# Two projections placed two logits earlier, and the waits ahead of the attention-value products gathered

## The chip, the cores and the metric

The kernel runs on one core of a Trainium2 chip. The core has five engines that run side by side, each through its own list of instructions, and meet only at semaphores: TensorE (PE, with its weight loads PEld), VectorE (DVE), ScalarE (ACT), GpSimd (POOL) and SyncE (SP, which starts transfers here). The metric is the device time of one execution in microseconds (us).

## The reference

One block of a vision network on 128 images of 384 channels and 14 x 14 pixels (196 positions), all in fp32:

```python
x = x + attention(_gn(x))                     # group norm, 32 groups
# attention:
q, k  = conv1x1_bn(x, qw..), conv1x1_bn(x, kw..)      # 8 heads of 32
v4    = conv1x1_bn(x, vw..)                           # 1024 channels, 8 heads of 128
vl    = depthwise 3x3 of v4, with scale and shift
attn  = q k^T * SCALE + ab[:, BIAS_IDXS]
attn  = einsum('bhij,gh->bgij', attn, th1w) + th1b    # heads mixed
attn  = softmax(attn)
attn  = einsum('bhij,gh->bgij', attn, th2w) + th2b    # heads mixed again
o     = relu(attn @ v + vl)
out   = conv1x1_bn(o, pw..)                           # 1024 -> 384
```

## The kernel before

The images go in 64 pairs; a round `step(t, first, last)` handles pair t, the first and the last outside a loop, the 62 others inside. Each engine has a list written by hand, so the order of the work is the order of the code, and a wait holds up all that stands behind it on its engine. Round t computes for pair t everything up to relu, and for pair t - 1 the output projection.

PE's round in order: two value tiles, four query and key tiles, six more value tiles (each 9 matmuls of 392 columns, since fp32 products are made of three products of high and low parts, `split3`, L320) with four groups of head scores (L376) between them; `project(t, 0)` (24 matmuls); the sums for the group norm; 14 logits (L431), each one matmul that mixes the heads for two image rows; `project(t, 1)` behind logit 4 and `project(t, 2)` behind logit 9; 14 uses of the mixing (L451, seven per image, four small matmuls in four bank halves each); then 8 units of attention times values (L473), two per pair of heads, in turn for the two images.

Between them stand: DVE, which turns each logit into scores with a row minimum (L782, two rows of a logit), makes the reciprocals of the softmax sums (L797 for the first image, behind logit 10; L800 for the second), adds each attention-value unit to the convolution (L822, semaphore `s_add`), and fills in the depthwise convolution. The latter is 64 steps (L737, eight taps of eight channel groups, two groups in turn) that `convs(count)` draws from one iterator at fixed places; `convs(64)` at u = 6 draws what is left, because adds 6 and 7 need the last two groups whole. ACT does the exp of 28 rows (L618, row n needs DVE's score of row n), the centre tap of each channel group (`conv_centre`, L505), the outputs of the projections (`projected`, L548) and the copy of each use of the mixing out of PSUM (L637, `s_mix_sb`), with two copies of the values by heads between (`head_major`, L541). POOL makes the mixing weights from the reciprocals (L891), POOL's part of the copies by heads, and parts of the norm.

The places that hold PE up: logit n from 4 on waits until DVE has scored logit n - 4; use 4 or more of the mixing waits for the copy of the use four before it (`s_mix_sb`, L445), the first four for DVE, and each for exp and for POOL's weights; attention-value unit 0 waits for the seven copies of the first image, unit 1 for all 14 (L467), unit u from 2 on for add u - 2 (L469); the first value tile of a round waits for add 6 of the round before and the second for add 7 (L389), because they write the same two banks of psA.

Of the kernel before, what the change touches and what calls it, by code (L numbers as in the profile page):

```python
# [43 lines left out]
def build(nc, A, out):  # L44
# [4 lines left out]
    with ExitStack() as ctx:  # L49
# [266 lines left out]
        def _(pe):  # L316
# [64 lines left out]
            def step(t, first, last):  # L381

                if first:
                    pe.wait_ge(s_wlo, 1)
                pe.wait_ge(s_xhi, t + 1)
                pe.wait_ge(s_xlo, t + 1)
                for m in range(2):
                    if not first:
                        pe.wait_ge(s_add, 8 * t - 1 + m)  # L389
                    qkv_tile(m, 4 + m).then_inc(s_v_mm, 1)  # L390
                    if first and m == 0:
                        bias_table()
                if first:
                    pe.wait_ge(s_wlo, 2)
                for m in range(4):
                    if m < 2:
                        pe.wait_ge(s_v_sb, VT * t + m + 1)
                    else:
                        pe.wait_ge(s_qk_sb, 4 * t + m - 1)
                    qkv_tile(m, m).then_inc(s_qk_mm, 1)  # L400
                for m in range(2, VT):
                    if m >= 4:
                        pe.wait_ge(s_v_sb, VT * t + m - 1)
                    else:
                        pe.wait_ge(s_qk_sb, 4 * t + m + 1)
                    if first and m == 4:
                        pe.wait_ge(s_wlo, 3)
                    qkv_tile(m, 4 + m).then_inc(s_v_mm, 1)
                    if m < 6:
                        head_scores(t, first, m - 2)  # L410
                if first:
                    pe.wait_ge(s_v_sb, VT)
                else:
                    project(t, 0, True)
                if not last:
                    pe.wait_ge(s_v_sb, VT * (t + 1))
                    pe.wait_ge(s_stat, 4 * (t + 1))
                    group_sums(t + 1)

                for n in range(RES):  # L420
                    img, b0 = n // 7, 2 * (n % 7)
                    if n == 0:
                        pe.wait_ge(s_score_a, 8 * t + 8)
                        pe.wait_ge(s_score_v, 8 * t + 8)
                    if n % 7 == 0:
                        pe.wait_ge(s_moved[2 * img], MOVES * (t + 1))
                    if n % 7 == 3:
                        pe.wait_ge(s_moved[2 * img + 1], MOVES * (t + 1))
                    if n >= 4:
                        pe.wait_ge(s_score, 28 * t + 2 * n - 6)  # L430
                    nc.tensor.matmul(logit_bank(n)[:, 0:2 * PIX], kron1[:, :, :].rearrange("p g i -> p (g i)"),  # L431
                                     by_head[:, img, b0 * PIX:(b0 + 2) * PIX], start=True, stop=True
                                     ).then_inc(s_logit_mm, 1)
                    if n in (4, 9) and not first:
                        if n == 4 and not last:
                            pe.wait_ge(s_gs, t + 2)
                        project(t, (n + 1) // 5, True)

                if first:
                    pe.wait_ge(s_ones_in, 16)  # L440
                for use, (img, n) in enumerate(USES):
                    if use < 4:
                        pe.wait_ge(s_score, 28 * t + 22 + 2 * use)
                    else:
                        pe.wait_ge(s_mix_sb, 14 * t + use - 3)  # L445
                    pe.wait_ge(s_exp, 28 * t + 14 * img + 2 * n + 2)
                    pe.wait_ge(s_mixw, 8 * t + 4 * img + group(2 * n + 1) + 1)
                    bank = mix_bank(use)[:, 0:4 * HP].rearrange("p (j g b i) -> p j g b i", j=2, g=NH, b=2)
                    for jc in range(2):
                        for b in range(2):  # L450
                            mm = nc.tensor.matmul(bank[:, jc, :, b, :],  # L451
                                                  probs[0:HP + 1, img, 2 * n + b, jc * HALF:(jc + 1) * HALF],
                                                  mixw[0:HP + 1, img, 2 * n + b, :].rearrange("p (g i) -> p g i", g=NH),
                                                  start=True, stop=True)
                    mm.then_inc(s_mix_mm, 1)
                if first:
                    pe.wait_ge(s_wplo, VT)
                else:
                    pe.wait_ge(s_pout, 3 * t)
                if not last:  # L460
                    pe.wait_ge(s_gs, t + 2)

                for u in range(8):
                    n, img = divmod(u, 2)
                    if n == 0:
                        pe.wait_ge(s_vt_sb[img], 2 * (t + 1))
                        pe.wait_ge(s_mix_sb, 14 * t + 7 * img + 7)  # L467
                    if u >= 2:
                        pe.wait_ge(s_add, 8 * t + u - 1)  # L469
                    for e in range(2):  # L470
                        g = 2 * n + e
                        for jc in range(2):
                            mm = nc.tensor.matmul(psA[:, u % 2, e * PIX:(e + 1) * PIX],  # L473
                                                  vt[0:HALF, img, jc, g * D:(g + 1) * D], attn[:, img, jc, g, :],
                                                  start=(jc == 0), stop=(jc == 1))
                    mm.then_inc(s_av_mm, 1)
# [6 lines left out]
        def _(act):  # L483
# [13 lines left out]
            def conv_centre(t, first, c):  # L497

                act.wait_ge(s_v_sb, VT * t + c + 1)
                if not first and c % 2 == 0:  # L500
                    act.wait_ge(s_olo, 6 * (t - 1) + c + 2) if c < 6 else act.wait_ge(s_olo_v, 2 * t)
                if c >= VT // 2:
                    act.wait_ge(s_logit_mm, 14 * t + c - 2)
                src = vpad[:, c, PITCH + 1:PITCH + 1 + ACC_ROWS * PITCH].rearrange("p (r w) -> p r w", w=PITCH)
                nc.scalar.activation(acc[:, c, :].rearrange("p (r w) -> p r w", w=RES), src[:, :, 0:RES],  # L505
                                     ACT.Identity, bias=l_t[:, c:c + 1], scale=taps[:, c, 4:5]).then_inc(s_conv0, 1)
# [44 lines left out]
            def step(t, first, last):  # L551
# [53 lines left out]
                if first:  # L605
                    act.wait_ge(s_wp, 16)
                    nc.scalar.copy(wp_hi[:, :, :], stage_p).then_inc(s_wphi, 1)
                if not first:
                    projected(t, 0)
                if not last:  # L610
# [3 lines left out]
                for n in range(2 * RES):  # L614
                    img, b = divmod(n, RES)
                    act.wait_ge(s_score, 28 * t + n + 1)
                    row = keys(img, b)
                    nc.scalar.activation(row, row, ACT.Exp,  # L618
                                         bias=nmax[:, img, b:b + 1], scale=-1.0,
                                         accum_out=rowsum[:, img, b:b + 1]).then_inc(s_exp, 1)  # L620
                    if n in (9, 19):
                        which = 1 if n == 9 else 2
                        conv_centre(t, first, 2 * which + 2)
                        conv_centre(t, first, 2 * which + 3)
                        if not first:
                            projected(t, which)
                for use, (img, n) in enumerate(USES):
                    act.wait_ge(s_mix_mm, 14 * t + use + 1)
                    if use == 0:
# [24 lines left out]
        def _(dve):  # L654
# [85 lines left out]
            def step(t, first, last):  # L740
# [30 lines left out]
                    dve.wait_ge(s_wlo, CT)  # L771
                for u in range(4):
                    score_copies(u)
                    convs(2 if u < 3 else 5)
                turn(0)
                convs(3)
                for n in range(RES):
                    wait_alone(dve, s_logit_mm, 14 * t + n + 1)
                    for r in (2 * n, 2 * n + 1):
# [5 lines left out]
                            in1=bias[:, at_:at_ + PIX].rearrange("p (r w) -> p r w", w=RES),  # L785
                            scale=-1.0, scalar=3.4028234e38, op0=ADD, op1=ALU.min,
                            accum_out=nmax[:, img, b:b + 1]).then_inc(s_score, 1)
                    if n == 4:
                        turn(1)
                        convs(2)  # L790
                    if n == 9:
                        convs(6)
                    if n == 10:
                        dve.wait_ge(s_exp, 28 * t + 14)
                        if not first:
                            dve.wait_ge(s_mixw, 8 * t)
                        nc.vector.reciprocal(rinv[:, 0, :], rowsum[:, 0, :]).then_inc(s_rinv, 1)  # L797
                convs(2)
                dve.wait_ge(s_exp, 28 * t + 28)
                nc.vector.reciprocal(rinv[:, 1, :], rowsum[:, 1, :]).then_inc(s_rinv, 1)  # L800
                convs(20)

                if first:
                    dve.wait_ge(s_wplo, VT)
# [177 lines left out]
```

## Time and profile before

| | |
|---|---|
| time, median of 3 runs | 4413.94 us (4413.38 to 4414.18) |
| the profiled execution | 4413.38 us, of which span 4411.6 us |
| PE busy | 4337.3 us, 98% of the span |
| PEld / DVE / ACT / POOL busy | 88% / 86% / 76% / 37% |
| chain that ended last | PE 76%, issue 13%, DVE 7%, ACT 3% |
| granted PE clock | 0.999 of full speed over the span |

A busy PE isn't PE at its peak: matmuls overlap in the record. Waits are shown with the engine that ended them, and a wait that is only just met shows nowhere; it has to be found from the times of both sides. The times in the timelines are microseconds from the start of the span, all of one round in the middle, 2000.22 to 2068.62.

### The profile page before, as it was taken

How to read it: one execution, taken by the hardware profiler on the slowest of the kernel's cores; microseconds unless marked ns; L12 is line 12 of the kernel's file. 1: busy time of each engine (PE TensorE's matmuls, PEld its weight loads, DVE VectorE, ACT ScalarE, POOL GpSimd, SP SyncE). 2: the span in 40 equal slices, each digit the busy share in tenths (PEclk: the TensorE clock that was granted, in tenths of full speed). 3: DMA queues.
4: the chain of work that ended last, by engine and by line, in shares of the span. 5: the costliest groups of instructions: out<-in, count | busy, mean ns of one | idle time of the engine just before them, and what ended most of it. 6: DMA issues, size and time to landing. Idle time of an engine off the chain costs nothing.

```text
span 4411.6 us, 99947 instructions
## 1 busy us (share of the span) xinstructions
PE 4337.3 (98%) x28802; PEld 3892.7 (88%) x28802; DVE 3798.4 (86%) x9120; ACT 3338.3 (76%) x8252; POOL 1637.9 (37%) x1672
## 2 busy tenths in 40 slices
PE   7999999999999999999999999999999999999999
PEld 6889888888888988989888888898888988989888
DVE  8888888888888888888888888888888888888887
ACT  7777777777777777777777777777777777777776
POOL 3433334333343343333433334333343343333433
PEclk9999999999999999999999999999999999999999
DMA  5554655546546455454554655545546455464553
GB/s 166 158 163 125 173 147 151 168 123 171 148 143 172 129 165 158 130 172 141 158 162 124 175 145 149 171 123 171 152 136 172 133 161 161 127 172 146 154 166 112
DMA packets 448284, 669.84 MB, mean 152 GB/s; under 512 B 23315, under 2 KB 340867, under 8 KB 448261
## 3 DMA queue, kind: packets, MB, share of 16 engines
q1 hardware_dynamic: 448262, 669.57, 52.4%
q8 instruction: 11, 0.18, 0.0%
q14 instruction: 11, 0.09, 0.0%
HBM read 356.15 MB, written 313.33 MB: 152 GB/s over the span
## 4 chain that ended last, share of the span: by engine, by line
PE 76%; issue 13%; DVE 7%; ACT 3%; DVEq 0%; POOL 0%; DMA 0%; ACTq 0%; SPq 0%; POOLq 0%
PE psA L320 48%; PE psA L473 12%; PE psL L431 6%; DVE psC L737 5%; PE psM L431 5%; PE psL L376 5%; ACT probs L618 3%; DVE shared L822 1%; DVE shared L737 1%; DVE probs L782 0%; PE psM L376 0%; DVEq L731 0%; PE psM L451 0%; PE psA L333 0%; DMA qa<-in_wqkv 0%
## 5 line engine op out<-in xcount | busy, mean ns | idle before, releaser
L737 DVE SCALAR_TENSOR_TENSOR psC<-vpad,par,psC 128x406 f32<-128x406 f32 x3072 | 1747.7, 634 | 0.0
L618 ACT ACTIVATE probs<-probs,nmax 112x196 f32<-112x196 f32 x1792 | 795.9, 447 | 104.8 <-DVE nmax L782 104.7
L320 PE MATMUL psA<-x_hi,w_lo 128*128 128x392 f32 x2304 | 824.3, 358 | 5.9 <-DVE x_lo L716 5.9
L320 PE MATMUL psA<-x_hi,w_hi 128*128 128x392 f32 x2304 | 786.4, 341 | 0.0
L320 PE MATMUL psA<-x_lo,w_hi 128*128 128x392 f32 x2304 | 786.3, 341 | 0.0
L473 PE MATMUL psA<-qa,shared 105*128 105x196 f32 x4096 | 707.6, 331 | 37.2 <-DVE shared L822 37.2
L473 PEld LDWEIGHTS psA<-qa,shared 105*128 105x128 f32 x4096 | 675.2, 190 | 56.2 <-DVE shared L822 56.2
L839 POOL TENSOR_TENSOR g_msq<-gs 128x2 f32<-128x2 f32 x63 | 12.3, 196 | 1700.6 <-ACT gs L527 1700.6
L891 POOL TENSOR_TENSOR mixw<-kron,rinv 112x448 f32<-112x448 f32 (+1 forms) x512 | 415.8, 845 | 466.0 <-DVE rinv L797 466.0
L320 PE MATMUL psA<-o_hi,wp_lo 128*128 128x392 f32 x1536 | 562.8, 366 | 0.0
L872 POOL TENSOR_TENSOR o_lo<-shared,o_hi 128x392 fp32r<-128x392 f32 x384 | 355.3, 956 | 452.8 <-ACT shared L513 445.8
L320 PE MATMUL psA<-o_lo,wp_hi 128*128 128x392 f32 x1536 | 523.2, 341 | 0.0
L320 PE MATMUL psA<-o_hi,wp_hi 128*128 128x392 f32 x1536 | 521.5, 340 | 0.0
L320 PEld LDWEIGHTS psA<-x_hi,w_lo 128*128 128x128 f32 x2304 | 433.0, 188 | 71.9 <-ACT vpad L557 49.3
L512 ACT ACTIVATE o_hi<-shared 128x392 fp32r<-128x392 f32 x512 | 269.4, 526 | 270.4 <-DVE shared L822 270.4
L557 ACT ACTIVATE vpad<-psA,par 128x392 f32<-128x392 f32 x512 | 349.0, 682 | 153.8 <-PE psA L320 149.0
L451 PEld LDWEIGHTS psM<-mixw,probs 113*105 113x105 f32 x4096 | 412.8, 171 | 55.1 <-DVE nmax L782 47.2
L451 PE MATMUL psM<-mixw,probs 113*105 113x112 f32 x4096 | 439.4, 260 | 16.0 <-POOL mixw L891 7.3
L737 DVE SCALAR_TENSOR_TENSOR psC<-vpad,par,shared 128x406 f32<-128x406 f32 x512 | 346.0, 698 | 118.3 <-ACT shared L505 116.9
L782 DVE CUSTOM_DVE_ANT_0 probs<-psL,bias 112x196 f32<-112x196 f32 x1024 | 329.5, 360 | 127.0 <-PE psL L431 124.8
L320 PEld LDWEIGHTS psA<-x_lo,w_hi 128*128 128x128 f32 x2304 | 434.8, 189 | 0.3 <-issue 0.3
L320 PEld LDWEIGHTS psA<-x_hi,w_hi 128*128 128x128 f32 x2304 | 432.6, 188 | 0.0
(81 smaller groups left out, 8281.0 us busy)
## 6 DMA issues: line engine op xcount, KB each, us to landing
head_rows<-qa SPq DMA_DIRECT2D x256, 600.2 KB
shared<-head_rows SPq DMA_DIRECT2D x256, 600.2 KB, 5.7
by_key<-qa SPq DMA_DIRECT2D x512, 224.0 KB, 4.4
qa<-by_key SPq DMA_DIRECT2D x128, 448.0 KB, 6.3
qk_room<-by_key SPq DMA_DIRECT2D x128, 448.0 KB, 6.9
xs<-in_x SPq DMA_DIRECT2D x64, 588.0 KB, 3.8
shared<-in_x SPq DMA_DIRECT2D x64, 588.0 KB, 3.8
out<-shared SPq DMA_DIRECT2D x63, 588.0 KB, 3.1
```

Source lines behind the costliest of these rows:

```text
L320: last = nc.tensor.matmul(dst, w, r, start=(begin and n == 0), stop=(end and n == 2))
L376: mm = nc.tensor.matmul(score_bank(r)[0:UNIT, kt * PIX:(kt + 1) * PIX], q[part_, kt, at_:at_ + UNIT], k[part_, kt, img * PIX:(img + 1) * P ...
L431: nc.tensor.matmul(logit_bank(n)[:, 0:2 * PIX], kron1[:, :, :].rearrange("p g i -> p (g i)"), by_head[:, img, b0 * PIX:(b0 + 2) * PIX], st ...
L451: mm = nc.tensor.matmul(bank[:, jc, :, b, :], probs[0:HP + 1, img, 2 * n + b, jc * HALF:(jc + 1) * HALF], mixw[0:HP + 1, img, 2 * n + b, : ...
L473: mm = nc.tensor.matmul(psA[:, u % 2, e * PIX:(e + 1) * PIX], vt[0:HALF, img, jc, g * D:(g + 1) * D], attn[:, img, jc, g, :], start=(jc == ...
L512: nc.scalar.activation(o_hi[:, 2 * n:2 * n + 2, img * PIX:(img + 1) * PIX], a, ACT.Relu).then_inc(s_relu, 1)
L557: nc.scalar.activation(dst[:, :, 0:RES, 0:RES], psA[:, m % 2, 0:COLS].rearrange("p (i r w) -> p i r w", i=2, w=RES), ACT.Identity, bias=qk ...
L618: nc.scalar.activation(row, row, ACT.Exp, bias=nmax[:, img, b:b + 1], scale=-1.0, accum_out=rowsum[:, img, b:b + 1]).then_inc(s_exp, 1)
L737: nc.vector.scalar_tensor_tensor(a if tap == 7 else sums, src, taps[:, c, TAPS[tap]:TAPS[tap] + 1], a if tap == 0 else sums, MUL, ADD).the ...
L782: nc.vector.tensor_tensor_reduce(out=keys(img, b), in0=logit_bank(n)[:, (r % 2) * PIX:(r % 2 + 1) * PIX].rearrange("p (r w) -> p r w", w=RES),
L872: nc.gpsimd.tensor_tensor(o_lo[sl], a, o_hi[sl].bitcast(f32), SUB).then_inc(s_olo, 1)
L891: nc.gpsimd.tensor_tensor(mixw[0:HP, img, b0:b0 + nb, :], k2, rinv[:, img, b0:b0 + nb].unsqueeze(2).broadcast_to([HP, nb, HP]), MUL).then_ ...
```

## The change

On PE the second and third projection move from behind logits 4 and 9 to behind logits 3 and 7, and the waits for the values and for the copies of the mixing, until now taken by units 0 and 1 each for its image, all stand ahead of unit 0. On ACT the outputs of the projections follow rows 7 and 15 instead of 9 and 19, and the four centres, two by two behind rows 9 and 19 until now, come singly behind rows 6, 9, 23 and 25. On DVE the steps of the convolution are drawn in other portions and the second transposition (`turn(1)`) follows logit 3.

```diff
@@ PE
-                    if n in (4, 9) and not first:
-                        if n == 4 and not last:
+                    if n in (3, 7) and not first:
+                        if n == 3 and not last:
                             pe.wait_ge(s_gs, t + 2)
-                        project(t, (n + 1) // 5, True)
+                        project(t, n // 4 + 1, True)
...
+                for img in range(2):
+                    pe.wait_ge(s_vt_sb[img], 2 * (t + 1))
+                pe.wait_ge(s_mix_sb, 14 * t + 14)
                 for u in range(8):
                     n, img = divmod(u, 2)
-                    if n == 0:
-                        pe.wait_ge(s_vt_sb[img], 2 * (t + 1))
-                        pe.wait_ge(s_mix_sb, 14 * t + 7 * img + 7)
                     if u >= 2:
                         pe.wait_ge(s_add, 8 * t + u - 1)
@@ ACT
+                CENTRES = {6: 4, 9: 5, 23: 6, 25: 7}
...
-                    if n in (9, 19):
-                        which = 1 if n == 9 else 2
-                        conv_centre(t, first, 2 * which + 2)
-                        conv_centre(t, first, 2 * which + 3)
-                        if not first:
-                            projected(t, which)
+                    if n in CENTRES:
+                        conv_centre(t, first, CENTRES[n])
+                    if n in (7, 15) and not first:
+                        projected(t, n // 8 + 1)
@@ DVE
                 for u in range(4):
                     score_copies(u)
-                    convs(2 if u < 3 else 5)
+                    convs(2 if u < 3 else 3)
                 turn(0)
                 convs(3)
...
-                    if n == 4:
+                    if n == 3:
                         turn(1)
-                        convs(2)
-                    if n == 9:
-                        convs(6)
+                        convs(3)
+                    if n == 7:
+                        convs(7)
...
-                convs(2)
+                convs(3)
                 dve.wait_ge(s_exp, 28 * t + 28)
                 nc.vector.reciprocal(rinv[:, 1, :], rowsum[:, 1, :]).then_inc(s_rinv, 1)
-                convs(20)
+                convs(17)
```

The lists of POOL and SP stay the same. What stands on ACT between the middle of the exp rows and the first copies of the mixing (psM and psL are the PSUM tiles that logits and mixing share), before:

```order
L618 ACTIVATE probs,rowsum<-probs,nmax 112x14x14 x10
L505 ACTIVATE shared<-vpad,par 128x406 x2
L548 ACTIVATE proj<-psA,par 128x392
L618 ACTIVATE probs,rowsum<-probs,nmax 112x14x14 x8
L637 COPY qa<-psM 105x16x28 x2
```

and in the changed kernel, where the exp has line 620:

```order
L620 ACTIVATE probs,rowsum<-probs,nmax 112x14x14 x6
L548 ACTIVATE proj<-psA,par 128x392
L620 ACTIVATE probs,rowsum<-probs,nmax 112x14x14 x8
L505 ACTIVATE shared<-vpad,par 128x406
L620 ACTIVATE probs,rowsum<-probs,nmax 112x14x14 x2
L505 ACTIVATE shared<-vpad,par 128x406
L620 ACTIVATE probs,rowsum<-probs,nmax 112x14x14 x2
L637 COPY qa<-psM 105x16x28 x2
```

Behind the output of the last projection stand twelve rows and two centres instead of eight rows. On DVE, the end of a round from the fifth add (L822) on, before:

```order
L822 TENSOR_TENSOR shared<-psA,shared 128x2x196
L737 SCALAR_TENSOR_TENSOR shared<-vpad,par,psC 128x406
L822 TENSOR_TENSOR shared<-psA,shared 128x2x196
L737 SCALAR_TENSOR_TENSOR shared<-vpad,par,psC 128x406
L822 TENSOR_TENSOR shared<-psA,shared 128x2x196 x2
L812 TENSOR_TENSOR o_lo<-shared,o_hi 128x2x196 x2
```

and in the changed kernel:

```order
L822 TENSOR_TENSOR shared<-psA,shared 128x2x196
L737 SCALAR_TENSOR_TENSOR psC<-vpad,par,psC 128x406
L822 TENSOR_TENSOR shared<-psA,shared 128x2x196
L737 SCALAR_TENSOR_TENSOR psC<-vpad,par,psC 128x406
L737 SCALAR_TENSOR_TENSOR shared<-vpad,par,psC 128x406 x2
L822 TENSOR_TENSOR shared<-psA,shared 128x2x196 x2
L812 TENSOR_TENSOR o_lo<-shared,o_hi 128x2x196 x2
```

The last two steps of the convolution, which stood one behind each of adds 4 and 5, now both stand ahead of adds 6 and 7. On PE, the first matmuls of the attention-value units, with the semaphores that they wait for, before:

```order
L473 MATMUL psA<-qa,shared 128x196 [waits s_mix_sb,s_vt_sb0,s_pout]
L473 MATMUL psA<-qa,shared 128x196 x3
L473 MATMUL psA<-qa,shared 128x196 [waits s_mix_sb,s_vt_sb1]
L473 MATMUL psA<-qa,shared 128x196 x3
L473 MATMUL psA<-qa,shared 128x196 [waits s_add]
```

and in the changed kernel:

```order
L451 MATMUL psM<-mixw,probs 105x8x14 x3
L473 MATMUL psA<-qa,shared 128x196 [waits s_vt_sb1,s_mix_sb,s_vt_sb0,s_pout]
L473 MATMUL psA<-qa,shared 128x196 x7
L473 MATMUL psA<-qa,shared 128x196 [waits s_add]
L473 MATMUL psA<-qa,shared 128x196 x3
```

Unit 1 has no wait of its own any more; unit 0 waits for all.

## Rows read from the trace of the kernel before

**Rows 1.** Stretches of one round: us, busy of PE, PEld, DVE, ACT, POOL (instructions), PEclk, DMA.
```profile
2000.22:2068.62 68.40, 67.67 (x452) 60.76 (x451) 59.18 (x142) 52.04 (x130) 25.50 (x27) 1.00 0.52 150
...
2046.48:2057.27 10.79, 10.79 (x112) 10.79 (x113) 10.44 (x23) 10.06 (x25) 8.31 (x10) 1.00 0.21 71
...
2057.27:2068.62 11.35, 10.76 (x66) 10.46 (x65) 9.97 (x19) 7.29 (x15) 6.66 (x6) 1.00 0.32 91
```

**Rows 2.** Waits, whole span: engine, what, releaser, total us, times, longest.
```profile
PEld psM L451 <- DVE nmax L782: 47.2, 63, 0.8
...
PE psA L473 <- DVE shared L822: 37.2, 63, 0.6
```

**Rows 3.** Timeline, PE: start, us, engine, line, operation, tiles, count, idle before.
```profile
2031.02 0.82 PE L431 MATMUL psL<-shared,kron 112*112 112x392 f32 x2
...
2035.97 0.82 PE L431 MATMUL psL<-shared,kron 112*112 112x392 f32 x2
...
2043.55 1.48 PE L431 MATMUL psM<-shared,kron 112*112 112x392 f32 x4
...
2046.48 1.75 PE L451 MATMUL psM<-mixw,probs 113*105 113x112 f32 x16
...
2049.61 1.70 PE L451 MATMUL psM<-mixw,probs 113*105 113x112 f32 x16
...
2057.27 2.83 PE L473 MATMUL psA<-qa,shared 105*128 105x196 f32 x16
...
2060.70 0.60 PE L473 MATMUL psA<-qa,shared 105*128 105x196 f32 x2 [0.59 <-DVE shared L822]
...
2068.62 0.48 PE L320 MATMUL psA<-x_hi,w_lo 128*128 128x392 f32 x1
```

**Rows 4.** Timeline, ACT, the same round.
```profile
2029.76 0.46 ACT L618 ACTIVATE probs<-probs,nmax 112x196 f32<-112x196 f32 x1 [0.65 <-DVE nmax L782]
...
2034.20 1.33 ACT L505 ACTIVATE shared<-vpad,par 128x406 f32<-128x406 f32 x2
...
2036.17 0.68 ACT L548 ACTIVATE proj<-psA,par 128x392 f32<-128x392 f32 x1 [0.64 <-PE psA L320]
...
2044.92 0.46 ACT L618 ACTIVATE probs<-probs,nmax 112x196 f32<-112x196 f32 x1 [0.50 <-DVE nmax L782]
...
2048.47 0.94 ACT L637 COPY qa<-psM 105x448 f32<-105x448 f32 x2
...
2050.24 1.05 ACT L541 COPY shared<-qk_room 105x1024 f32<-105x1024 f32 x1
...
2051.18 0.97 ACT L637 COPY qa<-psM 105x448 f32<-105x448 f32 x2
...
2057.47 0.53 ACT L637 COPY qa<-psM 105x448 f32<-105x448 f32 x1 [0.23 <-PE psM L451]
```

**Rows 5.** Timeline, DVE, the same round.
```profile
2044.52 0.36 DVE L782 CUSTOM_DVE_ANT_0 probs<-psM,bias 112x196 f32<-112x196 f32 x1 [0.99 <-PE psM L431]
...
2045.09 0.24 DVE L797 RECIPROCAL rinv<-rowsum 112x14 f32<-112x14 f32 x1
...
2048.76 4.42 DVE L737 SCALAR_TENSOR_TENSOR psC<-vpad,par,psC 128x406 f32<-128x406 f32 x8
...
2060.09 0.55 DVE L822 TENSOR_TENSOR shared<-psA,shared 128x392 f32<-128x392 f32 x1
...
2066.38 0.57 DVE L822 TENSOR_TENSOR shared<-psA,shared 128x392 f32<-128x392 f32 x1 [0.22 <-PE psA L473]
...
2066.86 0.63 DVE L737 SCALAR_TENSOR_TENSOR shared<-vpad,par,psC 128x406 f32<-128x406 f32 x1
...
2067.70 0.57 DVE L822 TENSOR_TENSOR shared<-psA,shared 128x392 f32<-128x392 f32 x1 [0.22 <-PE psA L473]
```

**Rows 6.** Timeline, POOL, the same round.
```profile
2045.40 3.24 POOL L891 TENSOR_TENSOR mixw<-kron,rinv 112x448 f32<-112x448 f32 x4 [7.40 <-DVE rinv L797]
...
2050.57 3.25 POOL L891 TENSOR_TENSOR mixw<-kron,rinv 112x448 f32<-112x448 f32 x4
```

## The prediction, made before the changed kernel was timed

> **What bounds the kernel now.** I read the page first: one core, span 4411.6 us, 64 rounds of one pair of images. Then the table of stretches for one round in the middle [rows 1]: from the first QKV matmul at 2000.22 to the next one at 2068.62 is 68.4 us, and PE is busy 67.67 of it. The granted clock is 1.00 in every stretch, so no term below is a matter of clock. A round is thus a row of matmuls with almost no holes, and time is lost or won only where a hole in PE opens or closes. The waits of the whole span [rows 2] name the holes: PE waits 37.2 us in 63 rounds (0.59 each) for the add of L822, and the weight loads of the mixing matmuls L451 wait 47.2 us (0.75 each, most of it under matmuls that still run). The two stretches where the change works show something the page's average hides: in the mixing stretch (2046.48 to 2057.27) ACT is busy 10.06 of 10.79 us and DVE 10.44, in the attention-value stretch (to 2068.62) DVE is busy 9.97 of 11.35. Over the whole round ACT has 24% idle, but not there.
>
> Then the timelines around these places. PE [rows 3]: a bias-logit matmul takes 0.66 (2031.02 begins the fifth, two of them 1.32), a projection of 24 matmuls 4.29 (2031.02 + 0.66 to 2035.97), a use of the mixing 0.767 (ten of them from 2049.61 to 2057.27), an attention-value unit 1.32 (2060.70 to 2068.62 are six). ACT [rows 4]: exp rows come every 0.444 us (2044.92 to 2048.47 are eight); the two centres take 1.33 together; the mixing copies then start at 2048.47, two microseconds after the mixing matmuls. DVE [rows 5] scores logit 10 from 2044.52, gives the reciprocal at 2045.09, and is late for the first add at 2060.09; POOL [rows 6] makes the mixing weights.
>
> The wait that matters is not in the list because it is just met: mixing use 4 writes a bank that the copy of use 0 must have emptied. It starts at 2049.61; copy 0 runs 2048.47 to 2049.00 (a copy takes about 0.53). ACT's slack is 0.6 us.
>
> **The change, part by part.** All times are on the clock of that round.
>
> Projections earlier (PE). The same matmuls in another order: logits 0 to 3, projection 1, logits 4 to 7, projection 2, logits 8 to 13. In sum nothing. Projection 1 starts at 2031.02 and ends 2035.31, four logits to 2037.95, projection 2 ends 2042.24 (before: 2043.55, so 1.31 earlier), six logits end at 2046.20, as before. No new wait: projection 1 needs the group sums' copy and projection 0's output, both done before ACT begins its exp rows at 2029.76, and logit 4 needs only the scoring of logit 0, whose first row that exp already reads.
>
> What follows on ACT. Its copy of projection 2 waits for that projection, and row 16 follows DVE's scoring of logit 8. Before, row 20 started 1.37 us after projection 2's end; so row 16 starts at 2042.24 + 1.37 = 2043.61. But behind it stand now 12 rows, not 8, and two single centres among them (after rows 23 and 25), where before all four centres were done. 12 x 0.444 = 5.33, two centres 1.25 (1.33 less their overlap with the next): the copies start at 2050.19 instead of 2048.47, 1.72 later. The time is lost earlier, because ACT has fewer rows to fill its waits for a projection with: rows 0 to 7 and a centre run from 2029.76 to 2033.94 and projection 1's result is there at 2035.51 (idle 1.57); rows 8 to 15 and a centre from 2036.68 to 2040.86, projection 2's at 2042.44 (idle 1.58). Both waits were 0.64 before [rows 4].
>
> Mixing start. The first mixing weights need the reciprocal behind logit 10 on DVE. It followed projection 2's end by 1.54 (2045.09); now logit 10 is the third behind it, not the first: 2042.24 + 0.97 + 3 x 0.66 = 2045.19. POOL starts 0.1 later, and the mixing too: +0.10. So the early projection does not bring the mixing forward.
>
> Mixing use 4. PE would reach it at 2049.71; copy 0 ends at 2050.19 + 0.53 = 2050.72, PE goes on at about 2050.77: +1.06. The later uses don't wait again: copies 0 to 3, a head-major copy (0.94 to the next), copies 4 to 6, as paced in rows 4, give copy 4 at 2053.4 (use 8 starts 2053.84) and copy 7 at 2055.7 (use 11 starts 2056.14). Second mixing weights: POOL begins them at 2050.57 [rows 6], 0.1 later now, with the reciprocal just there; the first of four is done at 2051.6, and use 7 starts 2053.07. Mixing ends at 2057.27 + 0.10 + 1.06 = 2058.43.
>
> The waits moved ahead of the attention-value loop. Before, unit 0 needed only the first image's copies, so it started at 2057.27 with copy 13 still to come (2057.47 to 2058.00). Now unit 0 waits for copy 13: 0.20 for the result plus 0.53 plus 0.06: +0.79. Behind the waiting matmul stands everything of PE. Against it: unit 2 stalled, starting 2060.70 where 2057.27 + 2 x 1.32 = 2059.91, for add 0 of a late DVE, 0.79 too. DVE now has 17 convolution steps behind the second reciprocal, not 20. They began 0.29 after ACT's last exp row gave way (2048.76), so now at 2050.48; 11.33 (2048.76 to 2060.09) less 3 x 0.55 brings DVE to 2060.16; unit 0 is there at 2059.22 + 1.32 + 0.2 = 2060.74. So that stall goes, and the stretch is 11.35 as before: net 0. The bounds of this term: -0.79 if the last copy were no wait, +0.79 if the stall stayed.
>
> Convolution steps on DVE: 14, three times 2, 3, 3, 3, 7, 3, 17 are 56 before the adds, where 58 stood. Six more follow adds 0 to 5, so two are left for u = 6, in front of add 6, where none was left. Add 5 starts at 2066.38, its step at 2066.86; two more steps at 0.55 and the last in full (0.63) end at 2068.59, so add 6 starts about 2068.62, not 2067.70. PE needs it for the first QKV tile of the next round (same bank) and gets it 0.61 after its start, as at 2060.09 to 2060.70: 2069.23 for 2068.62, +0.61, of which I take 0.60. Add 7 is hardly moved (2069.10 for 2069.03). The other slots lie where DVE waits for logits anyway: seven steps of 0.55 behind logit 7 run from about 2038.9 to 2042.8, and logit 8 is there at 2043.2.
>
> Sum: 0.10 + 1.06 + 0 + 0.60 = 1.76 us a round, 68.4 to 70.2. 63 rounds: 111 us. The profiled execution took 4413.38 (1.8 beyond its span; the median of the runs is 4413.94), so 4413.4 + 111 = about 4525 us, 2.5% slower. Bounds: the mixing term can be 0 (slack as now) to 1.72 + 0.1 (no slack at all), the tail 0.3 (DVE's idle of 0.22 ahead of each add taken up twice) to 0.9.
>
> **Rivals.** A, ACT's lag is absorbed and only the tail counts. For it: ACT is at 76% of the span, the projections end earlier, and no wait of PE on ACT stands in the trace. Against it: 10.06 busy of 10.79 in that stretch [rows 1], and 0.6 of slack against 1.72. It decides if copy 0 ends before 2049.7. 63 x 0.60 = 38: 4451 us. The Trainium skill, "Perfetto Trace Analysis", section "Identifying the Most-Contended Engine", says to take the engine with the highest occupancy as the bottleneck; taken over the span that is PE, and this rival would be its reading. The trace of this stretch speaks against using it on the average.
>
> B, the mixing wait comes but not the tail: add 6 is in time because DVE runs ahead of PE. Against: DVE waits 0.21 for each unit, so it can't be ahead. 63 x 1.16 = 73: 4487 us.
>
> C, faster: the gain of the DVE stall is real and the hoisted wait free. The place is the start of the attention-value stretch, the price -0.79 a round, and it decides if copy 13 is done when the mixing matmuls end and ACT has no lag; 63 x 0.79 = 50: 4364 us. Against: ACT starts copy 13 0.20 after its matmuls in any order [rows 4].
>
> D, the lag feeds on itself: head-major copies meet the later uses, POOL's second weights come late, or DVE reaches add 0 after 2060.74. Margins are only 0.4 to 0.5, so 0.4 to 1 more a round: 4550 to 4588.
>
> **Chances.** Forecast 0.63 (own range 4500 to 4548), A 0.07, B 0.13, C 0.06, D 0.08, no change because gains and losses cancel 0.03. The range for 8 in 10 takes in B and the near part of D: 4478 to 4560. A run of this kernel can tell about 0.2% from no change. Faster 0.06, same 0.03, slower 0.91.
>
> **What would show it.** In the profile after: a round of about 70.2 us with the clock still 1.00; a wait of PE (or of its weight load) at L451 for ACT's copy L637, about 1 us in 63 rounds; a wait at the first L473 for ACT's last copy, 0.6 to 0.8 us, and none for the first add; a wait of the first L320 of a round for DVE's add L822, 0.5 to 0.6 us; ACT idle about 1.5 us twice ahead of the output of a projection. If PE has no hole at the fifth use of the mixing the main term is wrong; if QKV starts without a hole, the second is.

## The result, and the profile after

The changed kernel takes 4530.16 us (median of 4 runs, 4529.63 to 4530.82) against 4413.66 us before on the same chip: ratio 1.0265, 95% interval 1.0247 to 1.0282. That is 116.5 us, or 1.85 us in each of 63 rounds. The profiled execution took 4529.53 us. Its page begins (engine busy in us and share):

```profile
span 4527.8 us, 99946 instructions
...
PE 4370.6 (97%) x28802; PEld 3901.6 (86%) x28802; DVE 3752.5 (83%) x9120; ACT 3323.2 (73%) x8252; POOL 1636.8 (36%) x1672
```

All engines are busy for a smaller share than before: PE 97% for 98%. A round in the middle, from first QKV matmul to first QKV matmul, its mixing stretch and its attention-value stretch, in the columns of [rows 1]:

```profile
1983.42:2053.63 70.21, 68.18 (x450) 60.91 (x450) 58.46 (x143) 51.83 (x130) 25.51 (x27) 1.00 0.50 148
...
2029.66:2041.65 11.99, 11.04 (x112) 10.84 (x112) 10.50 (x24) 11.48 (x29) 8.35 (x10) 1.00 0.14 53
...
2041.65:2053.63 11.98, 11.04 (x66) 10.58 (x64) 9.75 (x19) 7.11 (x15) 7.58 (x7) 1.00 0.32 101
```

The round is 70.21 us for 68.40. The mixing went from 10.79 to 11.99, the stretch behind it from 11.35 to 11.98, and what stands ahead of both is 46.24 for 46.26: +1.20, +0.63, -0.02. The 1.81 us of this round make 114 us in 63 rounds; where the other 2 us lie wasn't traced. The clock is 1.00 in all three. The waits of the whole span answer to [rows 2]; there DVE's add was the only one that PE had in every round at L473:

```profile
DVE rinv L800 <- ACT probs L620: 94.4, 64, 1.5
...
PEld psM L451 <- ACT qa L637: 71.2, 63, 1.1
...
PE psM L451 <- ACT qa L637: 59.8, 63, 1.0
...
PE psA L473 <- ACT qa L637: 40.0, 64, 0.7
...
PEld psA L320 <- DVE shared L822: 38.9, 63, 0.6
...
PE psA L320 <- DVE shared L822: 20.3, 64, 0.4
```

The add of L822 is gone from L473 and stands at L320, the round's first QKV tile; two waits for ACT's copy L637 are new. The timeline of PE shows where they lie [rows 3]:

```profile
2025.41 1.48 PE L431 MATMUL psL<-shared,kron 112*112 112x392 f32 x4
...
2029.66 1.75 PE L451 MATMUL psM<-mixw,probs 113*105 113x112 f32 x16
...
2031.25 1.70 PE L451 MATMUL psL<-mixw,probs 113*105 113x112 f32 x16
...
2033.90 1.78 PE L451 MATMUL psM<-mixw,probs 113*105 113x112 f32 x16 [0.95 <-ACT qa L637]
2035.52 1.70 PE L451 MATMUL psL<-mixw,probs 113*105 113x112 f32 x16
...
2040.12 1.70 PE L451 MATMUL psM<-mixw,probs 113*105 113x112 f32 x16
...
2042.43 1.76 PE L473 MATMUL psA<-qa,shared 105*128 105x196 f32 x9 [0.62 <-ACT qa L637]
```

The line of 2025.41 is logit 8, right behind projection 2. The mixing starts at 2029.66; uses 0 to 3 are two lines, and the fifth use waits: idle 0.95. The attention-value matmuls start at 2042.43 where the mixing's last two uses ended at 2041.65 (2040.12 + 1.53). And the next round:

```profile
2053.63 0.45 PE L320 MATMUL psA<-x_hi,w_lo 128*128 128x392 f32 x1 [0.32 <-DVE shared L822]
```

ACT's lines [rows 4] show the reason of the first hole, its two outputs of projections with 1.48 us of idle each, row 16, the first copies, and the last one, for which PE waits:

```profile
2018.69 0.68 ACT L548 ACTIVATE proj<-psA,par 128x392 f32<-128x392 f32 x1 [1.48 <-PE psA L320]
...
2025.61 0.68 ACT L548 ACTIVATE proj<-psA,par 128x392 f32<-128x392 f32 x1 [1.48 <-PE psA L320]
...
2026.79 0.46 ACT L620 ACTIVATE probs<-probs,nmax 112x196 f32<-112x196 f32 x1 [0.50 <-DVE nmax L782]
...
2033.34 0.94 ACT L637 COPY qa<-psM 105x448 f32<-105x448 f32 x2
...
2041.85 0.53 ACT L637 COPY qa<-psM 105x448 f32<-105x448 f32 x1 [0.23 <-PE psM L451]
```

DVE's lines [rows 5] are the first reciprocal, the second with its long idle, the first add, the last two convolution steps and adds 6 and 7 behind them:

```profile
2028.27 0.23 DVE L797 RECIPROCAL rinv<-rowsum 112x14 f32<-112x14 f32 x1
...
2033.46 0.24 DVE L800 RECIPROCAL rinv<-rowsum 112x14 f32<-112x14 f32 x1 [1.48 <-ACT probs L620]
...
2044.16 0.57 DVE L822 TENSOR_TENSOR shared<-psA,shared 128x392 f32<-128x392 f32 x1 [1.19 <-PE psA L473]
...
2051.80 1.18 DVE L737 SCALAR_TENSOR_TENSOR shared<-vpad,par,psC 128x406 f32<-128x406 f32 x2
...
2053.01 1.04 DVE L822 TENSOR_TENSOR shared<-psA,shared 128x392 f32<-128x392 f32 x2
```

### The profile page after: what moved, and what is told of

The parts are those of the page before. It is cut to its first block, busy times and chain, and to the rows that moved or that the text cites. A ratio compares the mean times of both kernels' runs of the same rounds, so it can differ in the third digit from the quotient of the medians.

```text
span 4527.8 us, 99946 instructions
## 1 busy us (share of the span) xinstructions
PE 4370.6 (97%) x28802; PEld 3901.6 (86%) x28802; DVE 3752.5 (83%) x9120; ACT 3323.2 (73%) x8252; POOL 1636.8 (36%) x1672
## 4 chain that ended last, share of the span: by engine, by line
PE 89%; ACT 5%; DVE 4%; issue 2%; POOL 0%; DMA 0%; ACTq 0%; DVEq 0%; SPq 0%; POOLq 0%
PE psA L320 47%; PE psA L473 13%; PE psM L451 8%; PE psL L431 6%; PE psM L431 5%; PE psL L376 5%; PE psL L451 4%; ACT probs L620 2%; ACT qa L637 1%; DVE probs L782 1%; DVE shared L737 1%; ACT shared L505 1%; DVE shared L822 1%; DVE nmax L782 1%; PE psM L376 0%
## 5 line engine op out<-in xcount | busy, mean ns | idle before, releaser
L737 DVE SCALAR_TENSOR_TENSOR psC<-vpad,par,psC 128x406 f32<-128x406 f32 x3072 | 1765.8, 634 | 0.0
L320 PE MATMUL psA<-x_hi,w_lo 128*128 128x392 f32 x2304 | 822.1, 357 | 26.2 <-DVE shared L822 20.0
L320 PE MATMUL psA<-x_hi,w_hi 128*128 128x392 f32 x2304 | 786.8, 341 | 0.0
L320 PE MATMUL psA<-x_lo,w_hi 128*128 128x392 f32 x2304 | 786.5, 341 | 0.0
L473 PE MATMUL psA<-qa,shared 105*128 105x196 f32 x4096 | 696.3, 331 | 40.0 <-ACT qa L637 40.0
L473 PEld LDWEIGHTS psA<-qa,shared 105*128 105x128 f32 x4096 | 677.0, 190 | 51.5 <-ACT qa L637 49.8
L891 POOL TENSOR_TENSOR mixw<-kron,rinv 112x448 f32<-112x448 f32 (+1 forms) x512 | 415.2, 843 | 497.2 <-DVE rinv L797 497.2
L320 PE MATMUL psA<-o_hi,wp_lo 128*128 128x392 f32 x1536 | 562.4, 366 | 0.3 <-DVE shared L822 0.3
L320 PEld LDWEIGHTS psA<-x_hi,w_lo 128*128 128x128 f32 x2304 | 433.0, 188 | 111.2 <-ACT vpad L557 49.3
L320 PE MATMUL psA<-o_lo,wp_hi 128*128 128x392 f32 x1536 | 523.9, 341 | 0.0
L320 PE MATMUL psA<-o_hi,wp_hi 128*128 128x392 f32 x1536 | 521.0, 339 | 0.0
L320 PEld LDWEIGHTS psA<-x_lo,w_hi 128*128 128x128 f32 x2304 | 434.6, 189 | 0.3 <-issue 0.3
L320 PEld LDWEIGHTS psA<-x_hi,w_hi 128*128 128x128 f32 x2304 | 432.7, 188 | 0.0
L737 DVE SCALAR_TENSOR_TENSOR psC<-vpad,par,shared 128x406 f32<-128x406 f32 x512 | 319.8, 647 | 128.6 <-ACT shared L505 127.2
```

The lines of the kernel that those rows point to most:

```text
L320: last = nc.tensor.matmul(dst, w, r, start=(begin and n == 0), stop=(end and n == 2))
L737: nc.vector.scalar_tensor_tensor(a if tap == 7 else sums, src, taps[:, c, TAPS[tap]:TAPS[tap] + 1], a if tap == 0 else sums, MUL, ADD).the ...
L891: nc.gpsimd.tensor_tensor(mixw[0:HP, img, b0:b0 + nb, :], k2, rinv[:, img, b0:b0 + nb].unsqueeze(2).broadcast_to([HP, nb, HP]), MUL).then_ ...
```

## The experiments

Ten kernels, each timed in three rounds (the first in five) beside the kernel before, whose median was 4413.25 us (the first four kernels), 4413.01 (the next four) and 4413.34 (the last two, which ran on another chip). The diffs name parts shown above.

**The gathered waits alone** (kernel before):

```diff
+                for img in range(2):
+                    pe.wait_ge(s_vt_sb[img], 2 * (t + 1))
+                pe.wait_ge(s_mix_sb, 14 * t + 14)
                 for u in range(8):
                     n, img = divmod(u, 2)
-                    if n == 0:
-                        pe.wait_ge(s_vt_sb[img], 2 * (t + 1))
-                        pe.wait_ge(s_mix_sb, 14 * t + 7 * img + 7)
```

> The kernel before, with only the waits for values and mixing copies gathered ahead of attention-value unit 0. Theory (two waits that replace each other): unit 0 starts 0.79 us later in each round, for ACT's last copy, and the stall of unit 2 on the first add of DVE (0.59 us idle of PE) goes, because that add ends at the same moment as before; together 0 us a round, time 4410 to 4418 us. Rival (the wait is plainly added): 0.79 x 63 = 50 us, about 4464 us, with both stalls in the waits.

4414.40 us, ratio 1.0003 (0.9994 to 1.0012). The wait on DVE's add vanished from PE's list and this one took its place:

```profile
PE psA L473 <- ACT qa L637: 40.0, 64, 0.7
```

In the kernel before it was 37.2 us for DVE's add. Two waits of about the same length replaced each other, as the forecast had it.

**The portions of the convolution alone** (kernel before):

```diff
-                    convs(2 if u < 3 else 5)
+                    convs(2 if u < 3 else 3)
...
                         turn(1)
-                        convs(2)
+                        convs(3)
                     if n == 9:
-                        convs(6)
+                        convs(7)
...
-                convs(2)
+                convs(3)
...
-                convs(20)
+                convs(17)
```

> The kernel before, with only the convolution steps drawn in the portions of the change (3 instead of 5, 3 instead of 2, 7 instead of 6, 3 instead of 2, 17 instead of 20), projections, centres and waits as before. Theory: DVE reaches the first add before PE needs it, so the stall at unit 2 goes (-0.79 us a round), and the two steps left in front of add 6 make the next round's first QKV tile wait (+0.60): -0.2 us a round, 4395 to 4408 us, with a PE wait L320 <- DVE L822 of about 0.3 to 0.6 us in 63 rounds and none at L473. Rival (the tail isn't real, it is DVE running behind after the mixing that makes it): no such wait, 4364 us. Rival (the stall at unit 2 has another cause): +0.6 a round, 4452 us.

4397.51 us, ratio 0.9964 (0.9951 to 0.9977): 0.25 us a round less. L473 waits for nothing any more and the tail is there:

```profile
PE psA L320 <- DVE shared L822: 20.4, 64, 0.4
```

So this part is a small gain by itself: a stall worth 0.79 goes, one of about 0.6 comes.

**Projections, their outputs and the centres** (changed kernel with the gathered waits undone and the tail mended; the other portions of the convolution stay as changed, so 19 steps stand behind the second reciprocal where the kernel before has 20):

```diff
-                for img in range(2):
-                    pe.wait_ge(s_vt_sb[img], 2 * (t + 1))
-                pe.wait_ge(s_mix_sb, 14 * t + 14)
...
+                    if n == 0:
+                        pe.wait_ge(s_vt_sb[img], 2 * (t + 1))
+                        pe.wait_ge(s_mix_sb, 14 * t + 7 * img + 7)
...
-                convs(17)
+                convs(19)
```

> The changed kernel with the waits of the attention-value units put back per image and 19 instead of 17 convolution steps behind the second reciprocal, so that none is left for the tail. What stays of the change is the place of the projections, of their outputs and of the centres. Theory: ACT comes 1.7 us late to the mixing copies, use 4 of the mixing waits 1.2 us, and DVE, later by its wait for the last exp row, is late for the first add by about as much as before: +1.2 to 1.3 us a round, 4488 to 4498 us. Rival (the lag is harmless and the loss lies in the waits): 4414 us.

4460.54 us, ratio 1.0107 (1.0091 to 1.0122). The sign is as expected, the size is not: 0.75 us a round where I gave 1.2 to 1.3. The stall at the mixing is the full one, but the one behind it shrank:

```profile
PE psM L451 <- ACT qa L637: 59.8, 63, 1.0
...
PEld psA L473 <- DVE shared L822: 26.4, 63, 0.4
```

The load wait for DVE at L473 is 26.4 us; in the kernel before it was

```profile
PEld psA L473 <- DVE shared L822: 56.2, 63, 0.9
```

The mixing ends 1.2 us later, and DVE isn't later by as much: its second reciprocal is, but behind it stand 19 steps for 20 (0.55), and two of them run 0.43 faster here (see the last section). My expectation had taken neither off. 1.20 less (56.2 - 26.4) / 63 = 0.47 is 0.73.

**The tail mended** in the changed kernel:

```diff
-                convs(17)
+                convs(19)
```

> The changed kernel with 19 instead of 17 convolution steps behind the second reciprocal, so that none is left in front of add 6. Theory: the wait of the first QKV tile for add 6 goes, 0.6 us a round, and the first add, for which DVE waited 1.19 us, is still in time: 4530 - 38 = 4488 to 4496 us. Rival (the steps cost wherever they stand): no change, 4530 us.

4493.05 us: 37.1 under the changed kernel, 0.59 a round. The wait of L320 for L822 is gone. This kernel differs from the one before it in this list by the gathered waits alone, so the change can be put together in steps: 0.75 us a round for the projections and centres, 0.52 for the gathered waits on top (4493.05 for 4460.54 us), 0.59 for the tail.

**The waits per image back** in the changed kernel:

```diff
-                for img in range(2):
-                    pe.wait_ge(s_vt_sb[img], 2 * (t + 1))
-                pe.wait_ge(s_mix_sb, 14 * t + 14)
...
+                    if n == 0:
+                        pe.wait_ge(s_vt_sb[img], 2 * (t + 1))
+                        pe.wait_ge(s_mix_sb, 14 * t + 7 * img + 7)
```

> The changed kernel with only the waits of the attention-value units put back per image. Theory: with DVE two steps ahead, no stall stands behind the hoisted wait any more, so it costs its full 0.78 us a round here (where alone, in the kernel before, it cost nothing): 4530 - 49 = about 4481 us. The stalls at use 4 of the mixing and at the first QKV tile stay. Rival (only the wait for add 0 comes in its place, as without the changed portions): 0.52 a round or less, 4497 us or more.

4474.90 us, ratio 1.0141 (1.0124 to 1.0157): 55.3 less, 0.88 a round, six microseconds more than expected in all. The hole ahead of unit 0 is 0.78; the rest is the restart behind it: from unit 0 to the next QKV matmul PE takes 11.20 us in the changed kernel (2042.43 to 2053.63) and 11.11 here (2016.95 to 2028.06). The same three lines of code cost 0.02 us a round in the first experiment, 0.52 with 19 steps behind the second reciprocal and 0.88 with 17: the later DVE is for the first add, the more of their price was already being paid.

**Two centres earlier** in the changed kernel, and nothing else:

```diff
-                CENTRES = {6: 4, 9: 5, 23: 6, 25: 7}
+                CENTRES = {6: 4, 9: 5, 13: 6, 14: 7}
```

> The changed kernel with only the centres 6 and 7 moved on ACT from behind rows 23 and 25 to behind rows 13 and 14, into the 1.48 us in which ACT waits for projection 2. Nothing else moves. Theory (ACT reaches the mixing copies late because of what stands behind its last projection output): copies start 1.25 us earlier, use 4 finds its bank nearly free, stall 0.95 us to 0: 1.1 to 1.2 us a round, 4454 to 4462 us. Rival (the late logits alone make the lag, 12 rows against 8): the copies stay late and the stall stays above 0.5 us: 4490 us or more.

4455.08 us: 75.1 less, 1.19 a round, the whole of the mixing's growth. ACT's last projection output and first copies, then PE's uses 0 and 4:

```profile
2062.96 0.68 ACT L548 ACTIVATE proj<-psA,par 128x392 f32<-128x392 f32 x1 [0.24 <-PE psA L320]
...
2069.46 0.94 ACT L637 COPY qa<-psM 105x448 f32<-105x448 f32 x2
```
```profile
2067.01 1.75 PE L451 MATMUL psM<-mixw,probs 113*105 113x112 f32 x16
...
2070.13 1.70 PE L451 MATMUL psM<-mixw,probs 113*105 113x112 f32 x16
```

ACT's idle ahead of the output is 0.24 where it was 1.48, the copies start 6.50 us behind it for 7.73 (2025.61 to 2033.34), and use 4 begins 3.12 after use 0, with no wait. Twelve rows alone fit; twelve rows and two centres don't.

**Three steps forward** (kernel before): what the change might have done for DVE.

```diff
                         turn(1)
-                        convs(2)
+                        convs(4)
                     if n == 9:
-                        convs(6)
+                        convs(7)
...
-                convs(20)
+                convs(17)
```

> The kernel before, with only three of the 20 convolution steps behind the second reciprocal moved into slots where DVE waited for logits (4 for 2 behind logit 4, 7 for 6 behind logit 9), so 17 stay and none is left for the tail. Theory: the stall of unit 2 on the first add goes and nothing comes for it, -0.79 us a round: about 4364 us. Rival (DVE's steps in the logit slots delay the scoring and with it ACT and the mixing): 4400 us or more.

4361.75 us, ratio 0.9883 (0.9866 to 0.9899): 0.81 us a round less, the stall at unit 2 gone and nothing in its place.

**The first reciprocal earlier too**, in the kernel just shown:

```diff
-                    if n == 10:
+                    if n == 9:
                         dve.wait_ge(s_exp, 28 * t + 14)
```

> As the run with the steps forward, and the first reciprocal on DVE taken behind logit 9 instead of logit 10, ahead of its wait for projection 2. Theory: the mixing waited up to 0.29 us for POOL's first weights; now it starts at the end of the logits, another 0.2 to 0.3 us a round, 4344 to 4352 us, and ACT's 0.6 us of slack at use 4 shrinks to 0.3 but holds. Rival (it was the score of the last logits that gated the mixing): no gain, 4364 us.

4339.50 us, ratio 0.9833 (0.9817 to 0.9850), the fastest of all and 0.35 a round under the one before it; a little more than I expected. 68 us in the middle, in the columns of [rows 1], and the seam between logits, mixing and attention times values:

```profile
2000.00:2068.00 68.00, 68.00 (x456) 61.69 (x455) 60.47 (x147) 52.77 (x134) 26.66 (x27) 1.00 0.54 157
```
```profile
2012.74 1.48 PE L431 MATMUL psL<-shared,kron 112*112 112x392 f32 x4
...
2014.06 1.70 PE L451 MATMUL psM<-mixw,probs 113*105 113x112 f32 x16
...
2017.13 1.70 PE L451 MATMUL psM<-mixw,probs 113*105 113x112 f32 x16
...
2024.79 10.46 PE L473 MATMUL psA<-qa,shared 105*128 105x196 f32 x62
```

PE is busy 68.00 of 68.00. The mixing starts 1.32 after the last logit pair began, without the 0.29 more of before (2044.87 + 1.32 to 2046.48), and its first two lines take 3.07 where they took 3.13 behind that hole: 0.35 in all. The three blocks follow without a hole.

**Early projections with all the rest in order**: the changed kernel with waits per image, centres behind rows 13 and 14, portions 5, 3, 3, 7, 3, 17, and the first reciprocal behind logit 7. Against the changed kernel, beside the waits put back as above:

```diff
-                CENTRES = {6: 4, 9: 5, 23: 6, 25: 7}
+                CENTRES = {6: 4, 9: 5, 13: 6, 14: 7}
...
-                    convs(2 if u < 3 else 3)
+                    convs(2 if u < 3 else 5)
...
-                    if n == 10:
+                    if n == 7:
                         dve.wait_ge(s_exp, 28 * t + 14)
```

> The projections behind logits 3 and 7 as in the change, with all that went wrong around them mended: waits of the attention-value units per image, centres 6 and 7 behind rows 13 and 14, convolution steps 5, 3, 7, 3, 17 (58 before the adds, none left for the tail), first reciprocal behind logit 7. Theory: it comes close to the best run (4339.5 us) but not under it, since PE has no hole there; ACT, with 12 rows behind its last projection output, is 0.1 to 0.3 us late at use 4: 4340 to 4355 us. Rival (the early projections have a gain of their own, once the rest is in order): under 4335 us. Rival (12 rows against 8 cost much more than the centres): 4400 us or more.

4357.66 us, ratio 0.9874 (0.9857 to 0.9890), 3 us outside my range. PE has one wait in every round at the mixing that the best kernel doesn't have:

```profile
PEld psM L451 <- ACT qa L637: 15.8, 63, 0.3
```

That is 0.25 us a round, and 18.2 us / 63 = 0.29 is the distance between the two. PE's timeline has the hole at use 4 and a slower restart behind it (2023.69 to 2025.46, then 1.62 for 1.53): 0.24 and 0.09. The place of the projections showed no gain of its own here: with 12 rows behind the last one ACT has no slack left.

**The third residual add moved** (the best kernel):

```diff
                 mixing_weights(t, first, 0)
+                if not first:
+                    residual(t, 2)
                 head_major(t, 0)
                 head_major(t, 1)
                 mixing_weights(t, first, 1)
-                if not first:
-                    residual(t, 2)
                 low(t, first, 0)
```

> The best run so far (steps forward, reciprocal early), with only POOL's third residual add L861 moved from behind the second mixing weights to behind the first, so that it no longer falls together with DVE's two convolution steps that read SBUF twice (first tap of groups 6 and 7, which then took 1.96 us for two, and L861 1.38 us, where they take 1.19 and 1.02 alone). Theory (the two hold each other up at SBUF): the mean of these steps falls to about 0.65 us and L861's to 1.02, and the time stays at 4339 us within 0.1%, since PE had no hole. Rival (it is something of the step itself, as its waits): the two steps stay at 1.9 us wherever L861 is.

4342.25 us, ratio 0.9839 (0.9823 to 0.9856): 2.75 us more than the best kernel, 0.06%, and on another chip, so the time stays within the 0.1% expected. The expectation on the steps missed: they took 1.94 us for two as before. The last section says what they met.

## Why the prediction was right, point by point

- The round: 70.16 forecast, 70.21 measured; 4525 us for 4530. Of the 5 us missing about 3 are in the 63 rounds; the other 2 weren't traced.
- ACT late at the copies: forecast as 1.72 us later in the round; the copies start 49.92 after the round's start, where it was 48.25: 1.67. The idles of 1.57 and 1.58 ahead of the outputs are 1.48 each. That the centres' place decides was shown by moving two of them (-1.19 us a round).
- Use 4 of the mixing: forecast +1.06. The third line of mixing starts 1.11 later than two undisturbed lines would end (2033.90 for 2029.66 + 3.13), and the restart costs 0.09 more (1.62 to the next line for 1.53): +1.20. The term was 0.14 too small: 0.09 is the restart, which I had not counted, and 0.05 is that PE came to this use 0.12 earlier than forecast (next point) and the copies only 0.05.
- The start of the mixing: forecast +0.10, measured -0.02. This step failed, by a small sum: behind the 0.97 to the first scoring I put three times 0.66, the pace of the logits, where the last of the three is only the scoring of logit 10 itself, 1.54 - 0.97 = 0.57 before. The right sum is 1.54 + 2 x 0.66 = 2.86 from 2025.41, and the trace has 2.86 (2028.27). The two misses nearly cancel in the mixing (1.16 forecast, 1.18 measured). That isn't only luck: the copy decides when PE goes on, so a mixing that starts sooner only waits longer for it.
- The gathered waits: forecast +0.79 - 0.79 = 0 against the kernel before. PE starts unit 0 0.78 after the mixing, and the later stall is gone; alone the waits cost 0.02 us a round. But the zero belongs to the pair: with DVE already ahead, the wait costs 0.88 a round, as putting it back showed, 0.09 more than the forecast had for it.
- The tail: forecast +0.60. The stretch grew by 0.63, and mending it gave 0.59. Adds 6 and 7 follow at once at 2053.01, and PE starts 0.62 after add 6.
- DVE ready for the first add: forecast with 0.58 us to spare, measured 1.19. About 0.43 of the 0.61 is that DVE's steps took less time than I had from the rows, of which the last section tells; most of the rest is PE, whose first unit came 0.22 later than forecast (60.74 us into the round for 60.52).
- Rival A (the lag is absorbed) would have given 4451 us, rival B (no tail) 4487, C 4364. A and B each have a run now that makes their condition true: early centres give 4455, the mended tail 4493. C's condition, copy 13 done when the mixing ends, holds in no run. Its gain of the DVE stall is real, but it was had (4362) with the waits left per image.
- The Trainium skill, "Perfetto Trace Analysis", section "Identifying the Most-Contended Engine", names the engine with the highest occupancy. Over the span that is PE before and after. In the mixing stretch it is ACT afterwards (11.48 of 11.99 us, PE 11.04), but before it was PE there too (10.79 of 10.79, ACT 10.06): the busy shares named ACT only once the hole was there. What named it ahead was the slack of 0.6 us at one handover.

## What to carry to other kernels

Look for waits that are just met. A buffer handed over 0.6 us ahead of need is in no list of waits, and a reordering that leaves every engine's work the same can spend it: after each such move, recompute who is late at the next handover, and put filler work (centres, convolution steps) into the idle that the move opens. Two stalls in a row on one engine are not a sum: take one away and the other may cover it or cost its full price, so test them alone and together.

## What the runs showed of the hardware

Two first-tap steps of the convolution, which read both operands from SBUF, take 1.19 us together where POOL does nothing beside them. In the kernel before they took 1.61, 0.42 more, when POOL's add L861 had started first and had 0.61 to go (POOL's line first, then DVE's):

```profile
2053.77 1.02 POOL L861 TENSOR_TENSOR shared<-proj,shared 128x392 f32<-128x392 f32 x1
```
```profile
2054.18 1.61 DVE L737 SCALAR_TENSOR_TENSOR psC<-vpad,par,shared 128x406 f32<-128x406 f32 x2
```

In the changed kernel POOL was done, and they did not stretch:

```profile
2036.98 1.03 POOL L861 TENSOR_TENSOR shared<-proj,shared 128x392 f32<-128x392 f32 x1
```
```profile
2038.50 1.19 DVE L737 SCALAR_TENSOR_TENSOR psC<-vpad,par,shared 128x406 f32<-128x406 f32 x2
```

With the portions alone DVE was first by 0.06 us, and then POOL's 1.02 us became 2.02. From DVE's start to POOL's end are 2.08, a little less than the pair's time and POOL's own one after the other (2.22):

```profile
2048.39 2.02 POOL L861 TENSOR_TENSOR shared<-proj,shared 128x392 f32<-128x392 f32 x1
```
```profile
2048.33 1.20 DVE L737 SCALAR_TENSOR_TENSOR psC<-vpad,par,shared 128x406 f32<-128x406 f32 x2
```

In the best kernel DVE was first by 0.12 us, and the two took turns. DVE's first step took its usual 0.64, L861 ended at 2021.91, and the second step, from 2020.96 on, took 1.41:

```profile
2020.53 1.38 POOL L861 TENSOR_TENSOR shared<-proj,shared 128x392 f32<-128x392 f32 x1
```
```profile
2020.41 1.96 DVE L737 SCALAR_TENSOR_TENSOR psC<-vpad,par,shared 128x406 f32<-128x406 f32 x2
```

And with L861 moved away, the pair met the mixing weights L891 instead, and both stretched (four of them take 3.24 us alone; L861 was back at 1.02, as expected):

```profile
2019.24 3.59 POOL L891 TENSOR_TENSOR mixw<-kron,rinv 112x448 f32<-112x448 f32 x4
```
```profile
2021.34 1.94 DVE L737 SCALAR_TENSOR_TENSOR psC<-vpad,par,shared 128x406 f32<-128x406 f32 x2
```

So it isn't L861 alone: L891, which reads SBUF too, does it as well. The many steps with one operand in PSUM run beside the same POOL instructions at 0.55 us apart, untouched. The Trainium skill, "SBUF — State Buffer", section "SBUF: two separate sides", says of the port pair that VectorE and GpSimd share that it is an exclusive lock, taken by a VectorE instruction with two SBUF inputs while GpSimd reads SBUF, and that the later one waits for the whole instruction. The traces agree with it. One step of the pair takes 0.64 us alone; where a POOL instruction was ahead of it, the step ended 0.44 to 0.46 us behind that instruction's end, in the kernel before (1.06, ended 2055.24, L861 2054.79), in the best kernel (ended 2022.37, L861 2021.91) and both times in the last (2022.42 and 2023.28, L891 2021.98 and 2022.84). The 2.02 us are L861 behind both steps. Why it came behind both there, and between them in the best kernel, the runs don't show. The meeting would account for the 0.43 us by which DVE beat my sum. It was not tried alone, since no run kept POOL silent there with the rest unchanged.
